# Self and cross attention on eight cores: late transfers in three portions, a new order of all steps, and three instead of four matmuls per slot in the banded scores

## The chip, the cores and the metric

One Trainium2 chip, eight of its cores. Each core runs the same program on one batch element (data parallel, nothing is exchanged). The metric is the device time of the slowest core in microseconds.

## The reference

Per batch element, x is [256, 128] and the context is [512, 128]; 16 heads of 8. L0 is a decoder layer: banded self attention (causal, window 64, with a bias that falls linearly with distance), cross attention over the context, a feed forward part of 512 with exact gelu; L1 is a second cross attention with RMS norms.

```python
i = jnp.arange(L)[:, None]; j = jnp.arange(L)[None, :]
mask = (j <= i) & (i - j < W)                      # W = 64
bias = slopes[:, None, None] * (j - i)
sa = _mha(x, x, swq, ..., mask, bias)
x = _layernorm(x + sa, g1, be1)
ca = _mha(x, mem, cwq, ..., None, None)
x = _layernorm(x + ca, g2, be2)
ff = gelu(x @ w1 + b1) @ w2 + b2
x = _layernorm(x + ff, g3, be3)
# L1: q = rmsnorm(x, g_q) Wq, k, v = rmsnorm(context, g_c) Wk, Wv; masked softmax over the context,
#     output Wo, residual, rmsnorm with g_out
```

## The kernel before, in words

Three attentions are called stages: A is self attention, B cross attention, C the second layer. The 256 queries are two tiles (t = 0, 1) of 128. The work is cut into some 190 steps, and the table ORDER (a string near the top) sets one order for all of them. A token such as `SA0.1@56+2` reads: step S (scores) of stage A, tile 0, part 1, with its result in PSUM banks 5 and 6 and two warm matmuls ahead of it. Each engine walks through the same table and does its share, so a step that moves in the table moves on every engine. Semaphores that count filled and emptied banks tie the engines together.

Steps of a stage: K, Q, V are the projections; X the maxima of the scores (VectorE reduces them, line 743 and in stage A line 738), M brings the negated maxima into the queries, S the scores (line 450 in stage A, 469 in B and C) with the exponential on ScalarE (line 678), P the weighted values (line 491), R the copy of their sum (line 632), D the division, W a transpose, O the output projection, N the norm. XT, CT are transposes, QS spreads the queries' bf16 parts (line 564, it needs the constant sel), H and BO small bias products, CN the norm of the context, T, U, F, G, Y the feed forward part, WF and LW fold gains into weights on GpSimd. The heads' scores in B and C are bf16 products of three parts of each fp32 number; K's parts are split on GpSimd (lines 1000 to 1004), written to DRAM by SP (line 314) and read back stacked (line 321). The first maxima of stage B wait for them (k_stacked, k_extra). Warm matmuls (line 375, on a tile of zeros) only keep TensorE at work.

In stage A the keys of a tile of queries are three blocks of 64: two halves of queries, each against its own and the previous block. fp32 matmuls appear in the trace as two passes, each with a weight load. The scores are computed with keys in the partitions, in PSUM halves of 64 rows: per slot (4 of them) and group (2) four matmuls of 64 columns. Two bf16 matmuls per half with the constant band mask the rest.

SP issues nearly all transfers. After the first five it waits for the second maxima of stage A to be filled, then issues at once: two extra rows tensors for the stacked K of stage B (2 x 128 KB), last (384 KB: the weights of stage C and the output projections), sel (768 KB), rows (ten vectors broadcast to all partitions, 640 KB). Then come K's parts. Behind the last weighted values of stage A come feed (512 KB), and the extra rows of stage C.

Of the kernel before, what the change touches and what calls it, by code (L numbers as in the profile page):

```python
# [18 lines left out]
P = 128  # L19
# [44 lines left out]
KA@6+7 QA@2 VA@3 XA0.1@01 XA0.0@45 VZC CTB@6 XA1.1@23 KB@1 MA0@6 XA1.0@45 SA0.0@23 LWC SA0.1@56 WFB MA1@2 PA0.0 HB@0  # L64
CN PA0.1 PA0.2 PA0.3 BO@1 RA0 DA0@6+2 SA1.0@23 WA0@4 SA1.1@01 OA0@5 PA1.0 NA0 PA1.1 CTC@4 PA1.2 PA1.3 RA1 XTB0@2 DA1@4
QB0@3 WA1@1 OA1@5+4 NA1 QSB0.0@3 KC@2 xB0.1@56+1 XB0.0@01+1 XTB1@4 QB1@2+3 QSB0.1@6 XB0.2@45 VB@0 QSB1.1@2+1 XB0.3@30
mB0.0@1 QSB1.0@6 xB0.5@34 SB0.1@01+2 xB0.4@56 mB0.1@2 XB0.7@34 SB0.0@01+1 XB0.6@56+1 SB0.3@23 mB0.2@4 xB1.0@01+2
SB0.2@23 xB1.1@56 PB0.0 SB0.5@01 SB0.4@23 MB0.3@4 PB0.1 XB1.3@56 SB0.7@01 XB1.2@23 SB0.6@45 PB0.2 xB1.4@01 mB1.0@6 WFF
PB0.3 xB1.5@23 RB0 SB1.1@45 MB1.1@0 HF@1 DB0@6 SB1.0@23 XB1.7@01 WB0@4 SB1.2@56 SB1.3@23 MB1.2@4 OB0@0 SB1.5@56
SB1.4@01 NB0 xB1.6@23+1 PB1.0 TB0@6 UB0@4+2 MB1.3@6 SB1.6@23+3 FB0@6 GB0 SB1.7@01 PB1.1 PB1.2 PB1.3 YB0 RB1 XTC0@0  # L70
DB1@2 QC0@5 WB1@2 OB1@6+1 QSC0.0@1 QSC0.1@3 NB1 xC0.0@01 TB1@4 xC0.1@23+1 UB1@6+1 XC0.2@01 XC0.3@52 mC0.0@4+2 FB1@6
GB1 SC0.0@45+2 SC0.1@01+1 YB1 VC@6 xC0.5@45+2 xC0.4@23+2 XTC1@1 QC1@0+3 mC0.1@5 PC0.0 xC0.7@23 xC0.6@01 SC0.2@45
QSC1.0@6+1 SC0.3@23 MC0.2@5 QSC1.1@4 xC1.1@01 SC0.5@56 xC1.0@23+1 mC0.3@4 SC0.4@01 XC1.2@56 PC0.1 XC1.5@01 mC1.0@2+1
SC0.7@56 xC1.3@34 PC0.2 XC1.4@12 SC0.6@56 SC1.0@34+1 SC1.1@01 MC1.1@2 XC1.6@56 PC0.3 SC1.2@23 xC1.7@01 SC1.3@56
MC1.2@4+1 PC1.0 RC0 SC1.4@01 SC1.5@23 MC1.3@5+1 DC0@4+1 SC1.7@56 SC1.6@01 PC1.1 PC1.2 WC0@3 PC1.3 OC0@0 RC1 DC1@5+1
NC0 WC1@3+1 OC1@0+1 NC1
# [81 lines left out]
def one_batch(nc, a, out, plan):  # L158
    STEPS, ACT_AT, DVE_AT, SPLIT_AT = plan.steps, plan.act_at, plan.dve_at, plan.split_at
    RAW_AT, BEFORE = plan.raw_at, plan.before  # L160

    with ExitStack() as ctx:
# [6 lines left out]
        def sems(name, n):  # L169
# [38 lines left out]
        ident, marks = sb("ident", [P, P]), sb("marks", [P, 3 * P], BF16)  # L208
# [3 lines left out]
        identb, band, first_band = (marks[:, i * P:(i + 1) * P] for i in range(3))  # L212
# [9 lines left out]
        bob, b2b, gam, bet = rows[:, 0:2, :], rows[:, 2, :], [rows[:, 3 + i, :] for i in range(4)], \  # L222
            [rows[:, 7 + i, :] for i in range(3)]
# [19 lines left out]
        feed_loaded, rows_loaded, mask_loaded = sem("feed_loaded"), sem("rows_loaded"), sem("mask_loaded")  # L243
# [58 lines left out]
        def _(sp):  # L302
# [6 lines left out]
            def stack_k(s):  # L309
# [8 lines left out]
                for half in range(2):  # L318
                    for g in range(2):
# [30 lines left out]
        def _(pe):  # L350
# [80 lines left out]
            def own_scores(step):  # L431
# [65 lines left out]
            def fill(step):  # L497
# [22 lines left out]
                elif name in ("Q", "K", "V"):  # L520
# [19 lines left out]
                    else:  # L540
                        for c in range(4):
                            src = x_pad[:, c * BLK:c * BLK + P] if s == "A" else ctxT[s][:, c * P:(c + 1) * P]
                            mm = nc.tensor.matmul(dst[:, c * P:(c + 1) * P], src, w_of[s][2], start=True, stop=True)  # L543
# [23 lines left out]
                elif name == "M" and s == "A":  # L567

                    need(dve_emptied, max(DVE_AT["X", s, t, i] for i in range(2)) + 1)
# [135 lines left out]
        def _(dve):  # L705
# [103 lines left out]
            def last_layer_norm(t, dst):  # L809
                at, steps, i = NORM_AT["F"], norm_steps[t], 2  # L810
                dve.wait_ge(rows_loaded, 16)
# [342 lines left out]
```

## Time and profile before

| | us |
|---|---|
| time, median of 3 runs | 119.13 (117.95 to 119.14) |
| profiled execution | 119.27 |
| its span, slowest core (core 2) | 117.5 |
| spans of the eight cores | 110.7 to 117.5 |
| TensorE busy, core 2 | 103.8 (88%) |
| VectorE, ScalarE, GpSimd busy, core 2 | 73.9, 68.2, 48.1 |

The span runs from a core's first to its last instruction; the profiled execution's own time is 1.8 us longer. PE is TensorE's matmuls, PEld its weight loads, DVE VectorE, ACT ScalarE, POOL GpSimd, SP the engine that issues transfers; a q behind a name is its sequencer. "issue" in a chain of waits is time in which the engine waited for nothing that the profile shows. PEclk is the granted clock in tenths of 2.4 GHz.

### The profile page before, as it was taken

The numbers are of one execution on the slowest core, as the hardware profiler recorded it, in microseconds if no ns is written. First come the engines' busy times: TensorE is split into PE (matmuls) and PEld (weight loads), VectorE is DVE, ScalarE is ACT, GpSimd is POOL, SyncE is SP. The second block draws the span as 40 slices with busy tenths as digits, with TensorE's granted clock in tenths as the row PEclk, the third lists the DMA queues.
The fourth block names the chain that finished last, engine by engine and source line by source line (L and its number), as shares of the span: only waits on it lengthen the run. The fifth ranks groups of instructions, "written<-read, shape, count | busy, mean of one in ns | idle before, by whom it ended". The sixth has DMA issues, their size and how long they took to land.

```text
span 117.5 us, 3974 instructions; the slowest of 8 cores (110.7 to 117.5 us)
## 1 busy us (share of the span) xinstructions
PE 103.8 (88%) x1698; PEld 68.3 (58%) x1698; DVE 73.9 (63%) x159; ACT 68.2 (58%) x112; POOL 48.1 (41%) x131
## 2 busy tenths in 40 slices
PE   6999995699988997899997999789999989999930
PEld 2777674557866374356665668454656645567610
DVE  5747647230215799996988515569868899853151
ACT  2281433104332657698869996358874985989300
POOL 7996199760040593335520603034154231630011
PEclk9999999555579999999999999999999999999997
DMA  3847998192007407480000000000000000000000
GB/s 94 160 131 117 214 362 293 25 210 51 0 0 221 54 6 273 132 142 0 6 0 0 6 0 6 0 0 0 6 0 0 0 6 0 6 3 6 0 22 22
DMA packets 5969, 7.56 MB, mean 64 GB/s; under 512 B 688, under 2 KB 5312, under 8 KB 5952
## 3 DMA queue, kind: packets, MB, share of 16 engines
q1 hardware_dynamic: 5488, 7.10, 23.7%
q8 instruction: 13, 0.21, 0.8%
q10 hardware_dynamic: 432, 0.21, 0.6%
q14 instruction: 4, 0.03, 0.1%
q0 software_dynamic: 32, 0.00, 0.0%
HBM read 5.59 MB, written 1.70 MB: 62 GB/s over the span
## 4 chain that ended last, share of the span: by engine, by line
PE 57%; DVE 24%; issue 8%; POOL 5%; ACT 3%; POOLq 1%; DVEq 0%
DVE negmax L743 16%; PE pv L491 11%; PE ps L375 8%; PE ps L450 5%; PE ps L469 5%; PE ps L397 4%; PE ps L425 4%; POOL rs L970 3%; PE ps L543 2%; PE ps L577 2%; PE ps L602 2%; PE ps L539 2%; PE ps L588 2%; PE ps L438 1%; PE ps L585 1%
## 5 line engine op out<-in xcount | busy, mean ns | idle before, releaser
L678 ACT ACTIVATE probs<-ps 128x1024 f32<-128x1024 f32 x36 | 35.4, 1024 | 12.8 <-PE ps L450 8.6
L743 DVE TENSOR_REDUCE negmax<-ps 128x1 f32<-128x512 f32 (+1 forms) x46 | 38.8, 893 | 2.9 <-PE ps L397 2.6
L491 PE MATMUL pv<-probs,vp 128*32 128x128 f32 (+1 forms) x640 | 20.9, 278 | 2.3 <-issue 2.3
L375 PE MATMUL ps<-idle 128*128 128x512 bf16 x56 | 19.6, 422 | 1.8 <-DVE idle L706 1.0
L970 POOL TENSOR_TENSOR rs<-ms,minushalf 128x1 f32<-128x1 f32 x10 | 5.6, 565 | 33.9 <-DVE ms L796 24.1
L491 PEld LDWEIGHTS pv<-probs,vp 128*32 128x32 f32 x640 | 16.3, 118 | 5.5 <-issue 4.4
L375 PEld LDWEIGHTS ps<-idle 128*128 128x128 bf16 x56 | 5.7, 111 | 6.8 <-issue 2.7
L675 ACT ACTIVATE qst<-ps,cols 128x512 bf16<-128x512 f32 x8 | 5.5, 688 | 3.8 <-PE ps L564 3.7
L684 ACT CAST qst<-ps 3x256 bf16<-3x256 f32 x16 | 5.7, 359 | 2.5 <-PE ps L577 2.3
L738 DVE TENSOR_REDUCE mz<-ps 128x8 f32<-128x1024 f32 x4 | 4.9, 1226 | 3.3 <-PE ps L425 3.2
L564 PE MATMUL ps<-qs,sel 128*128 128x128 bf16 x96 | 6.7, 219 | 0.2 <-DVE qs L772 0.2
L879 DVE TENSOR_TENSOR y<-ps,res 128x128 f32<-128x128 f32 x6 | 1.7, 290 | 8.0 <-PE ps L588 6.0
L955 POOL TENSOR_SCALAR mcap<-negmax 128x4 f32<-128x4 f32 x8 | 1.9, 237 | 11.3 <-DVE negmax L743 11.2
L469 PE MATMUL ps<-qst,kstB 64*128 64x128 bf16 x128 | 6.0, 218 | 0.5 <-ACT probs L678 0.3
L450 PEld LDWEIGHTS ps<-qz,kz 32*64 32x64 f32 x256 | 5.6, 176 | 1.2 <-issue 1.2
L450 PE MATMUL ps<-qz,kz 32*64 32x64 f32 x256 | 6.3, 266 | 0.0
L397 PE MATMUL ps<-kstC,qst 64*128 64x512 bf16 x32 | 6.0, 384 | 0.3 <-ACT probs L678 0.2
L397 PE MATMUL ps<-kstB,qst 64*128 64x512 bf16 x32 | 6.2, 385 | 0.1
L564 PEld LDWEIGHTS ps<-qs,sel 128*128 128x128 bf16 x96 | 5.8, 98 | 0.7 <-DVE qs L772 0.4
L469 PE MATMUL ps<-qst,kstC 64*128 64x128 bf16 x128 | 5.8, 218 | 0.4 <-DVE negmax L743 0.2
L632 ACT COPY raw<-pv 128x256 f32<-128x256 f32 x6 | 2.2, 372 | 6.8 <-PE pv L491 6.8
L469 PEld LDWEIGHTS ps<-qst,kstB 64*128 64x128 bf16 x128 | 3.8, 94 | 3.4 <-ACT probs L678 0.9
(143 smaller groups left out, 170.1 us busy)
## 6 DMA issues: line engine op xcount, KB each, us to landing
sel<-in_c_sel_dram SPq DMA_DIRECT2D x1, 768.0 KB, 7.0
kstB<-k_parts_B SPq DMA_DIRECT2D x4, 192.0 KB, 4.5
kstC<-k_parts_C SPq DMA_DIRECT2D x4, 192.0 KB, 3.9
rows<-in_vectors_dram SPq DMA_DIRECT2D x1, 640.0 KB, 8.2
feed<-in_feed_dram SPq DMA_DIRECT2D x1, 512.0 KB, 5.4
cross<-in_last_dram SPq DMA_DIRECT2D x1, 384.0 KB, 5.1
k_parts_B<-ksB SPq DMA_DIRECT2D x1, 384.0 KB, 6.5
k_parts_C<-ksC SPq DMA_DIRECT2D x1, 384.0 KB, 3.0
```

The source lines that it names most:

```text
L375: nc.tensor.matmul(dst.rearrange("p (a b) -> p a b", b=P), idle[:, :], idle[:, :].rearrange("p (o b) -> p o b", o=1).to_broadcast([P, 4, P ...
L397: nc.tensor.matmul(both[g], q[half_rows(g), n, :], k[half_rows(g), n, :], start=True, stop=True).then_inc(dve_filled, 1)
L450: mm = nc.tensor.matmul(dst[BLK * half:BLK * half + BLK, g, at:at + BLK], kz[rows, j, key:key + BLK], qz[rows, t, j, c * BLK:c * BLK + BLK ...
L469: mm = nc.tensor.matmul(dst[:, g, c * P:(c + 1) * P], k[half_rows(g), n, c * P:(c + 1) * P], q[half_rows(g), n, :], start=(c == 0), stop=( ...
L491: mm = nc.tensor.matmul(pv[32 * j:32 * j + 32, t, dst:dst + n], vp[i][:, 2 * t + c if s == "A" else c, 4 * quad + j, :], probs[t][:, src:s ...
L564: mm = nc.tensor.matmul(dst[:, j * P:(j + 1) * P], sel[:, 4 * n + j, part, :], qs[:, t, part, :], start=(j == 0 and part == 0), stop=(j == ...
L675: ins = nc.scalar.activation(qst[t][:, 4 * n:4 * n + 4, :], src.rearrange("p (l q) -> p l q", q=P), ACT.Identity, bias=one_rows)
L678: ins = nc.scalar.activation(probs[t][:, n * 1024:(n + 1) * 1024].rearrange("p (g n) -> p g n", g=2), src, ACT.Exp, scale=SCALE)
L684: ins = nc.scalar.copy(qst[t][mine, 2 * n:2 * n + 2, :], src[mine, 0:2 * P].rearrange("p (l q) -> p l q", q=P))
L738: nc.vector.tensor_reduce(to.rearrange("p j (g c) -> p g j c", c=32)[:, :, :, 0], banks_of(step.key).rearrange("p g (j k) -> p g j k", j=S ...
L743: return nc.vector.tensor_reduce(dst[..., n:n + 1], src, AX.X, ALU.max, negate=True)
L970: nc.gpsimd.tensor_tensor(rs[:, t:t + 1], ms[:, t:t + 1], minushalf[:, 0:1], ALU.pow).then_inc(power_done[t], 1)
```

## The change

Three edits. First, the transfers behind the first five are let go in three portions: last and the first four vectors at the second maxima; sel and the extra rows at the first scores of stage A; the other six vectors behind feed. The vectors are reordered so that the first four are those that are needed first, the one semaphore becomes two, and the product that needs a late vector moves on GpSimd behind feed. Second, the banded scores: the middle block of keys serves both column halves, so it takes one matmul of 128 columns instead of two of 64; for that the odd 64-row blocks lie in the other half of PSUM, with a turned mask and V's odd chunks computed in two halves, swapped. Third, ORDER is replaced as a whole.

```diff
-KA@6+7 QA@2 VA@3 XA0.1@01 XA0.0@45 VZC CTB@6 XA1.1@23 KB@1 MA0@6 XA1.0@45 SA0.0@23 LWC SA0.1@56 WFB MA1@2 PA0.0 HB@0
+KA@5+8 QA@4 VA@6+1 VZC XA0.1@01 XA0.0@34 XA1.1@56 MA0@4 XA1.0@01 SA0.0@56 CTB@3 CN MA1@2 HB@5+1 KB@4 SA0.1@23 SA1.0@01
...
-        identb, band, first_band = (marks[:, i * P:(i + 1) * P] for i in range(3))
+        identb, band, first_band, turned_band = (marks[:, i * P:(i + 1) * P] for i in range(4))
...
-            sp.wait_ge(dve_filled, DVE_AT["X", "A", 0, 1] + 1)
-            load_extra(sp, "B")
-            sp.dma_start(cross[:, 3 * P:], a["last"]).then_inc(last_loaded, 16)
-            sp.dma_start(sel[:, :, :, :].rearrange("p l i n -> p (l i n)"), a["c_sel"]).then_inc(sel_loaded, 16)
-            sp.dma_start(rows[:, :, :], a["vectors"].rearrange("(o v) d -> o v d", o=1).to_broadcast([P, 10, D])
-                         ).then_inc(rows_loaded, 16)
+            def load_rows(first, last, loaded):
+                sp.dma_start(rows[:, first:last, :],
+                             a["vectors"][first:last, :].rearrange("(o v) d -> o v d", o=1
+                                                                   ).to_broadcast([P, last - first, D])
+                             ).then_inc(loaded, 16)
+
+            sp.wait_ge(dve_filled, DVE_AT[own_steps["X"][1]] + 1)
+            sp.dma_start(cross[:, 3 * P:], a["last"]).then_inc(last_loaded, 16)
+            load_rows(0, 4, rows_first)
+            sp.wait_ge(act_filled, ACT_AT[own_steps["S"][0]] + 1)
+            sp.dma_start(sel[:, :, :, :].rearrange("p l i n -> p (l i n)"), a["c_sel"]).then_inc(sel_loaded, 16)
+            load_extra(sp, "B")
             stack_k("B")
             sp.wait_ge(pv_done, BEFORE["R", "A", 1, 0]["P"])
             sp.dma_start(feed[:, :], a["feed"]).then_inc(feed_loaded, 16)
+            load_rows(4, 10, rows_rest)
             load_extra(sp, "C")
...
                 for c in range(2):
                     for g in range(2):
                         nc.tensor.matmul(dst[:, g, :].rearrange("p (j c q) -> p c j q", c=2, q=BLK)[:, c],
-                                         band_of(t, c)[half_rows(g), :],
+                                         (turned_band if c == 1 else band_of(t, 0))[half_rows(g), :],
...
-                    for c in range(2):
-                        for half in range(2):
-                            key = (2 * t + c + half) * BLK
-                            for g in range(2):
-                                rows = group_rows(2 * n + g)
-                                at = j * P + c * BLK
-                                mm = nc.tensor.matmul(dst[BLK * half:BLK * half + BLK, g, at:at + BLK],
-                                                      kz[rows, j, key:key + BLK],
-                                                      qz[rows, t, j, c * BLK:c * BLK + BLK],
-                                                      start=False, stop=(j == SLOTS - 1 and c == 1),
-                                                      skip_group_check=True)
+
+                    for block, first, last in ((0, 0, BLK), (1, 0, P), (2, BLK, P)):
+                        half, key = block % 2, (2 * t + block) * BLK
+                        for g in range(2):
+                            rows = group_rows(2 * n + g)
+                            mm = nc.tensor.matmul(dst[BLK * half:BLK * half + BLK, g, j * P + first:j * P + last],
+                                                  kz[rows, j, key:key + BLK], qz[rows, t, j, first:last],
+                                                  start=False, stop=(j == SLOTS - 1 and block > 0),
+                                                  skip_group_check=True)
...
+                            if s == "A" and c % 2 == 1:
+                                for half in range(2):
+                                    first = (c + 1 - half) * BLK
+                                    mm = nc.tensor.matmul(to[BLK * half:BLK * half + BLK, :],
+                                                          x_pad[:, first:first + BLK], w_of[s][2], start=True,
+                                                          stop=True)
...
+    turned_band = np.roll(band, BLK, 1)
```

TensorE before, from the second maxima of tile 1 on (line 425 is a maxima group, 539 cross attention's K, 571 the maxima's transpose for the queries, 450 a scores group, 491 weighted values):

```order
L425 MATMUL ps<-kz,qz 64x128 x16
L539 MATMUL ps<-ctxTB,cross 128x512
L571 MATMUL ps<-ident,mz 128x128 x4
L408 MATMUL ps<-marks 64x512 x4
L425 MATMUL ps<-kz,qz 64x128 x16
L438 MATMUL ps<-marks 128x4x64 x4
L450 MATMUL ps<-qz,kz 64x64 x32
L438 MATMUL ps<-marks 128x4x64 x4
L450 MATMUL ps<-qz,kz 64x64 x32
L571 MATMUL ps<-ident,mz 128x128 x4
L491 MATMUL pv<-probs,vp 32x64 x8
```

And the same place after, from inside the first scores group (line 458) to the start of the second; 525 is the context's transposes, 546 cross attention's K:

```order
L458 MATMUL ps<-qz,kz 64x128 x2
L458 MATMUL ps<-qz,kz 64x64 x4
L458 MATMUL ps<-qz,kz 64x128 x2
L458 MATMUL ps<-qz,kz 64x64 x2
L525 MATMUL ps<-ident,cin 128x128 x4
L587 MATMUL ps<-ident,mz 128x128 x4
L384 MATMUL ps<-idle 128x512
L564 MATMUL ps<-cols,cross 128x1
L546 MATMUL ps<-ctxTB,cross 128x512
L447 MATMUL ps<-marks 128x4x64 x4
```

The context's transposes and K went from ahead of the first scores to behind them, and one warm matmul came in between; the scores now are groups of 64 and 128 columns.

GpSimd before, around the split of cross attention's K (lines 1000 to 1004) and the norm of the context (1009, 1011):

```order
L1000 TENSOR_TENSOR krB<-krB,ksB 128x512
L1002 CAST ksB<-krB 128x512
L1004 TENSOR_TENSOR ksB<-krB,ksB 128x512
L926 TENSOR_SCALAR w_last<-cross,cols 128x128 x3
L931 TENSOR_SCALAR kmask<-kmu 1x512
L908 TENSOR_SCALAR w_fold<-cross,cols 128x128
L1009 TENSOR_TENSOR crs<-cms,minushalf 128x4
L1011 TENSOR_TENSOR cn<-cin,crs 128x512
```

After (1017 to 1021 is the split, 1026 and 1028 the norm):

```order
L1026 TENSOR_TENSOR crs<-cms,minushalf 128x4
L1028 TENSOR_TENSOR cn<-cin,crs 128x512
L1017 TENSOR_TENSOR krB<-krB,ksB 128x512
L1019 CAST ksB<-krB 128x512
L1021 TENSOR_TENSOR ksB<-krB,ksB 128x512
L924 TENSOR_SCALAR w_fold<-cross,cols 128x128
L992 TENSOR_TENSOR res<-x,bo 128x128 x2
```

The norm of the context now stands ahead of K's split.

## Rows read from the trace of the kernel before

**Rows 1.** The cores of the profiled execution: span, mean granted clock.

```profile
core 1: 110.7 us, clock 0.998
core 2: 117.5 us, clock 0.935
...
core 5: 111.9 us, clock 1.000
...
core 7: 111.6 us, clock 0.987
```

**Rows 2.** The page of core 2: busy totals, then granted clock and DMA by slice.

```profile
PE 103.8 (88%) x1698; PEld 68.3 (58%) x1698; DVE 73.9 (63%) x159; ACT 68.2 (58%) x112; POOL 48.1 (41%) x131
...
PEclk9999999555579999999999999999999999999997
DMA  3847998192007407480000000000000000000000
```

**Rows 3.** Windows of core 2: busy time (instructions) by engine, clock, DMA share, GB/s.

```profile
25.00:30.00 5.00, 5.00 (x127) 3.67 (x129) 0.55 (x2) 1.18 (x2) 1.20 (x3) 0.50 0.44 76
```

**Rows 4.** The same window of core 7.

```profile
25.00:30.00 5.00, 4.28 (x143) 3.33 (x139) 1.75 (x7) 3.06 (x6) 1.60 (x4) 1.00 0.42 74
```

**Rows 5.** Chain of waits of core 2: start us, duration us, what.

```profile
13.76 1.03 PE ps L425 x32
...
15.12 1.09 PE ps L450 x64
...
19.24 2.35 issue
...
25.79 1.91 PE ps L450 x64
...
39.87 2.41 DVE negmax L743 x3
```

**Rows 6.** Chain of waits of core 7.

```profile
19.06 2.08 issue
...
30.45 0.86 PE ps L375 x4
...
34.03 2.41 DVE negmax L743 x3
...
79.18 1.09 PE ps L543 x8
```

**Rows 7.** Chain of waits of core 1.

```profile
18.54 1.58 issue
```

**Rows 8.** The page of core 2, section 3: instruction packets, MB, share of engines.

```profile
q8 instruction: 13, 0.21, 0.8%
```

**Rows 9.** Timeline of core 7: start us, duration us, engine, line, operation.

```profile
18.96 1.02 DVE L891 MEMSET mparts<- 128x512 uint32 x2
...
14.19 1.15 POOL L1000 TENSOR_TENSOR krB<-krB,ksB 128x512 f32<-128x512 f32 x1 [3.39 <-ACT krB L665]
...
22.45 1.04 POOL L1011 TENSOR_TENSOR cn<-cin,crs 128x512 f32<-128x512 f32 x1
...
21.52 2.63 SPq L321 DMA_DIRECT2D kstB<-k_parts_B  x4
...
35.14 1.16 POOL L1000 TENSOR_TENSOR krC<-krC,ksC 128x512 f32<-128x512 f32 x1
...
41.29 2.69 SPq L321 DMA_DIRECT2D kstC<-k_parts_C  x4
```

**Rows 10.** The page of core 2, section 6: size and us to landing.

```profile
sel<-in_c_sel_dram SPq DMA_DIRECT2D x1, 768.0 KB, 7.0
kstB<-k_parts_B SPq DMA_DIRECT2D x4, 192.0 KB, 4.5
...
k_parts_B<-ksB SPq DMA_DIRECT2D x1, 384.0 KB, 6.5
k_parts_C<-ksC SPq DMA_DIRECT2D x1, 384.0 KB, 3.0
```

More of the change, by code:

```diff
@@ L69 @@
[L69 to L73, printed above, removed]
@@ L74 @@
[L74 to L76 removed]
+KA@5+8 QA@4 VA@6+1 VZC XA0.1@01 XA0.0@34 XA1.1@56 MA0@4 XA1.0@01 SA0.0@56 CTB@3 CN MA1@2 HB@5+1 KB@4 SA0.1@23 SA1.0@01
+PA0.0 PA0.1 PA0.2 PA0.3 WFB RA0 BO@5 DA0@6 WA0@3+1 OA0@4+1 SA1.1@12 PA1.0 PA1.1 CTC@0+1 NA0 PA1.2 PA1.3 RA1 LWC XTB0@2
+DA1@1 QB0@6 WA1@5+2 OA1@4 NA1 QSB0.0@2 KC@4 XB0.0@30 XTB1@6+2 xB0.1@12+1 QB1@3+1 QSB0.1@6 VB@4 xB0.2@01 QSB1.1@3
@@ new lines @@
+xB0.3@45 QSB1.0@6 xB0.5@23 mB0.0@0+1 xB0.4@56+1 SB0.1@01 mB0.1@2+1 XB0.7@34 SB0.0@01 xB0.6@56+1 SB0.3@23 mB0.2@4
+xB1.0@01 PB0.0 xB1.1@56 SB0.2@23 MB0.3@4+1 SB0.5@01 SB0.4@23 xB1.3@56 PB0.1 SB0.7@01 xB1.2@23 SB0.6@56 PB0.2 xB1.4@01
+mB1.0@4 xB1.5@23 PB0.3 RB0 SB1.1@45 MB1.1@0 HF@1 DB0@6 SB1.0@23 XB1.7@10 WB0@4+1 SB1.2@56 WFF MB1.2@2 SB1.3@34 OB0@1
+SB1.5@56 NB0 SB1.4@01+1 XB1.6@32 PB1.0 TB0@6 UB0@3+1 MB1.3@6+1 SB1.6@01+2 FB0@6 GB0 SB1.7@45 PB1.1 PB1.2 PB1.3 RB1 YB0
+XTC0@0+1 DB1@3 QC0@4+1 WB1@0 OB1@2+1 NB1 QSC0.0@0 xC0.0@23+2 TB1@6+2 xC0.1@45 xC0.2@01+1 UB1@2 QSC0.1@6 xC0.3@45
@@ L77 @@
+MC0.0@0 FB1@2 SC0.0@34+1 VC@0+1 SC0.1@12+3 GB1 YB1 xC0.5@56 XTC1@0+3 xC0.4@23 QC1@4+2 mC0.1@6 PC0.0 xC0.7@23 SC0.2@45
+xC0.6@01 QSC1.0@6 SC0.3@23 MC0.2@5 QSC1.1@4 xC1.1@01 SC0.5@56 XC1.0@23+1 mC0.3@4+2 SC0.4@01 XC1.2@56+2 PC0.1 xC1.5@01
+XC1.3@34 mC1.0@2 SC0.7@56+1 PC0.2 XC1.4@12 SC0.6@56 SC1.1@01 SC1.0@34 MC1.1@2 XC1.6@56 PC0.3 xC1.7@01 RC0 SC1.2@23
+SC1.3@56 MC1.2@4 PC1.0 SC1.4@12 SC1.5@34 MC1.3@0 DC0@6 SC1.6@12 PC1.1 SC1.7@34 PC1.2 PC1.3 RC1 WC0@5 DC1@3+1 OC0@4
+WC1@0+3 OC1@5+1 NC0 NC1
 """
@@ L160, in one_batch @@
     RAW_AT, BEFORE = plan.raw_at, plan.before
+    own_steps = {name: [s.key for s in STEPS if (s.name, s.stage) == (name, "A")] for name in "XS"}
     with ExitStack() as ctx:
@@ L205, in one_batch @@
         minushalf, spare = sb("minushalf", [P, 8]), sb("spare", [P, 8])
-        ident, marks = sb("ident", [P, P]), sb("marks", [P, 3 * P], BF16)
+        ident, marks = sb("ident", [P, P]), sb("marks", [P, 4 * P], BF16)
         place = sb("place", [P, LQ])
@@ L221, in one_batch @@
         rows = sb("rows", [P, 10, D])
-        bob, b2b, gam, bet = rows[:, 0:2, :], rows[:, 2, :], [rows[:, 3 + i, :] for i in range(4)], \
-            [rows[:, 7 + i, :] for i in range(3)]
+        bob, b2b = rows[:, 0:2, :], rows[:, 4, :]
+        gam, bet = [rows[:, i, :] for i in (2, 5, 7, 9)], [rows[:, i, :] for i in (3, 6, 8)]
         kmu, kmask = sb("kmu", [1, LK], U8), sb("kmask", [1, LK], BF16)
@@ L242, in one_batch @@
         ctx_loaded, cross_loaded, last_loaded = sem("ctx_loaded"), sem("cross_loaded"), sem("last_loaded")
-        feed_loaded, rows_loaded, mask_loaded = sem("feed_loaded"), sem("rows_loaded"), sem("mask_loaded")
+        feed_loaded, rows_first, rows_rest, mask_loaded = (sem("feed_loaded"), sem("rows_first"), sem("rows_rest"),
+                                                           sem("mask_loaded"))
         k_extra = {s: sem(f"k_extra_{s}") for s in "BC"}
@@ L541, in fill @@
                         for c in range(4):
-                            src = x_pad[:, c * BLK:c * BLK + P] if s == "A" else ctxT[s][:, c * P:(c + 1) * P]
-                            mm = nc.tensor.matmul(dst[:, c * P:(c + 1) * P], src, w_of[s][2], start=True, stop=True)
+                            to = dst[:, c * P:(c + 1) * P]
+                            if s == "A" and c % 2 == 1:
[4 more added lines that the diff above has]
+                                                          stop=True)
+                            else:
+                                src = x_pad[:, c * BLK:c * BLK + P] if s == "A" else ctxT[s][:, c * P:(c + 1) * P]
+                                mm = nc.tensor.matmul(to, src, w_of[s][2], start=True, stop=True)
                 elif name == "H":
@@ L567, in fill @@
                 elif name == "M" and s == "A":
+                    need(ident_loaded, 16)
                     need(dve_emptied, max(DVE_AT["X", s, t, i] for i in range(2)) + 1)
@@ L810, in last_layer_norm @@
                 at, steps, i = NORM_AT["F"], norm_steps[t], 2
-                dve.wait_ge(rows_loaded, 16)
+                dve.wait_ge(rows_rest, 16)
                 nc.vector.scalar_tensor_tensor(z[:, t, :], y[:, t, :], bag[:, t, 0:1], gam[i], ALU.subtract, ALU.mult
@@ L843, in _ @@
                     if name == "BO":
-                        dve.wait_ge(rows_loaded, 16)
+                        dve.wait_ge(rows_first, 16)
                         nc.vector.tensor_tensor(bo2[:, :, :], src[:, 0:2 * D].rearrange("p (i d) -> p i d", d=D), bob,
@@ L913, in fold_feed @@
                 nc.gpsimd.tensor_scalar(w1_fold[:, :], w1, gain_cols[:, 1:2], None, ALU.mult).then_inc(fold1_made, 1)
+                pool.wait_ge(rows_rest, 16)
+                nc.gpsimd.tensor_tensor(res_bias[:, 1, :], bet[1], b2b, ALU.add).then_inc(res_bias_made, 1)
             def bias_columns():
@@ L1066, in shape_constants @@
     c["c_ident"] = np.eye(P, dtype=np.float32)
+    turned_band = np.roll(band, BLK, 1)
     c["c_marks"] = np.concatenate([np.eye(P, dtype=np.float32).astype(bf)] + [np.concatenate([b, b])
-                                  for b in (band, first_band)], 1)
+                                  for b in (band, first_band, turned_band)], 1)
     c["c_extra"] = np.zeros((ROW_X, LK), bf)
@@ L1134 @@
     given["feed"] = np.concatenate([w1] + list(w2.reshape(FF // P, P, D)), 1)
-    given["vectors"] = np.stack(take("L0_xattn_sbo", "L0_xattn_cbo", "L0_xattn_b2", "L0_xattn_g1", "L0_xattn_g2",
-                                     "L0_xattn_g3", "L1_xattn_g_out", "L0_xattn_be1", "L0_xattn_be2",
-                                     "L0_xattn_be3"))
+    given["vectors"] = np.stack(take("L0_xattn_sbo", "L0_xattn_cbo", "L0_xattn_g1", "L0_xattn_be1", "L0_xattn_b2",
+                                     "L0_xattn_g2", "L0_xattn_be2", "L0_xattn_g3", "L0_xattn_be3",
+                                     "L1_xattn_g_out"))
     given.update(shape_constants())
```

7 lines of the change are left out of this document (1 added, 6 removed).

## The prediction

> **What bounds the kernel now.** I read the view of the cores first [rows 1]. The reader is to see that the eight cores run one program and end apart: cores 1 and 5 at 110.7 and 111.9 us with a granted TensorE clock of 0.998 and 1.000, core 7 at 111.6 with 0.987, core 2 at 117.5 with 0.935. The time of a run is that of the slowest core: 119.27 us for the profiled execution, which is core 2's 117.5 and 1.8 around it; the median shown is 119.13, so the sum can be made against this execution. Next comes the page of core 2 [rows 2]: TensorE is busy 88% of the span, VectorE and ScalarE about 60%; one stretch, slices 8 to 12 of 40 (20.6 to 35 us), has half the clock; and just ahead of it, in slices 5 to 7 (12 to 20.6 us), the DMA engines are 80 to 90% busy or more. The windows [rows 3] give the same in numbers: the clock is 0.50 at 25 to 30 us (the lower of its two levels, 1.2 for 2.4 GHz) with TensorE busy all the time, while core 7 [rows 4] keeps 1.00.
>
> The chain of waits of core 2 [rows 5] says what came first: at 19.24 us TensorE stands 2.35 us for "issue", that is, for nothing the profile shows, in the middle of a group of matmuls (the weighted values of self attention). Core 7 does so at 19.06 for 2.08 us and core 1 at 18.54 for 1.58 [rows 6, 7]: the same instruction on all, whatever the clock. A wait for data would show a releaser. I take it for a wait for instructions: the page has 13 packets of kind "instruction" with 0.21 MB [rows 8], 16 KB each, and TensorE has 1698 weight loads and 1698 matmuls [rows 2], so about 260 of its instructions to a packet; counted in the program's order (an fp32 matmul is two passes, each with its weight load) the stall stands behind some 700 of them. The packet has to pass the DMA engines just when they are full: sel and the rows are issued behind the second self maxima (near 10 us), and sel took 7.0 us to land [rows 10].
>
> The Trainium skill (Runtime: NRT & Kernel Launch, "Instruction fetch mechanics") has blocks of 16 KiB, 256 instructions, which agrees with the packets. But it also states that TensorE's memory holds 2048 instructions and that crossing a block is mostly hidden; by that rule 700 instructions in is no place for a fetch stall, the 2 us have another cause, and no transfer that is moved touches them (rival 3 below).
>
> What the clock then costs is read by comparing cores: the first three maxima of cross attention start at 39.87 us on core 2 and 34.03 on core 7 [rows 5, 6], 5.8 us apart, and the ends differ by as much (117.5 and 111.6). So the whole excess of the slow cores is made between 19 and 35 us. A group of 64 score matmuls shows it: 1.09 us at 15.12, 1.91 at 25.79 [rows 5].
>
> **The change, part by part.**
>
> *Late transfers in three portions.* Before, 256 + 384 + 768 + 640 KB are issued in one row after the second self maxima, then K's parts (768 KB). After: the same signal releases only 384 + 256 KB (last, four rows of vectors); the first self scores release sel and the extra rows of K (1024 KB); six rows of vectors go behind feed. I place the steps by durations of core 7. The first self scores are filled near 15.0 us, and by my count the block that was late is asked for at about the same point, when 640 KB issued 5 us earlier are through (sel's own 768 KB took 7.0 us among 2 MB [rows 10]). So the packet meets empty engines, and it is needed later too: the new order puts cross attention's context transposes, K and a bias column ahead of the last two self scores, so that instruction 700 comes near 20 us. **The stall goes: -2.1 us** (ends: 0, if it isn't the fetch, and -2.8 on no better evidence than that core 2 had 2.35). What is late next: the following block, asked for at 20 us and needed 250 instructions later, near 25; K's stores run then, at half load, so I leave it at nothing.
>
> *Clock.* With the stall gone I expect no core to fall: cores 1 and 7 kept 1.00 through 1.6 and 2.1 us of it [rows 4, 6, 7], and the longest wait left in that stretch is the divide, transpose and output projection of tile 0, which now stand alone on TensorE (in the old order a scores group of 1.1 us lies between them): about 0.9 us in pieces, with two warm matmuls among them. **-5.8 us on the slowest core** (ends: 0 and -5.8).
>
> *Three matmuls instead of four.* Per slot and group two 64-column matmuls with the same keys become one of 128; 64 passes of 64 columns become 32 of 64 and 16 of 128, as many columns. Is it count or columns that costs? Maxima with 32 passes of 128 columns take 1.03 us, scores with 64 passes of 64 take 1.09 [rows 5]: columns, nearly alone. So a quarter fewer instructions is worth 0.06 us of 1.09 per group at most by this row, four groups: **-0.2 us** (ends: -1.1, a quarter of four times 1.09, if time goes by count, and +0.5, if the long one on one half of the array holds back the short ones on the other). 128 fewer instructions also put the block borders elsewhere. V pays for it with two more matmuls, four passes (its odd chunks have their halves swapped): 8 such passes take 1.09 us [rows 6], so 0.5 if the halves don't run side by side and 0 if they do. Two more warm matmuls stand before the first maxima, 0.86/4 = 0.2 us each [rows 6]. Together **+0.5 us** (ends +0.4 and +1.0).
>
> *The new order of self attention's end.* What lay under the two late scores is now partly exposed (0.9 us, above); some of it comes back, as tile 0's norm is then made earlier and its transpose has nothing to wait for. By estimate **+0.4** (0 to +0.9). Per path, then: -2.1 - 0.2 + 0.5 + 0.4 = **-1.4 at the first cross maxima**, 34.03 to about 32.6 on core 7.
>
> *K of cross attention goes later.* This is the step to watch. Before, GpSimd starts to split K at 14.19 us and the four stacked loads are issued at 21.52 [rows 9]. Now K's matmul is behind the first scores and GpSimd has the context's norm ahead to do, which itself waits for VectorE. The last self maxima are reduced near 15.2 us by my placing, and from VectorE's first instruction of that pair of steps to GpSimd's last it was 18.96 to 23.49 [rows 9], 4.5 us: the split starts near 19.7. From there to the loads was 7.3 us under full DMA engines and 6.2 for the last layer (35.14 to 41.29 [rows 9]); I take 6.2, as the engines are emptier: 25.9. Four loads are issued in some 2.7 us [rows 9] and take about 4.5 each [rows 10], side by side: landed near 31, a little earlier than the 31.8 at which the first cross maxima want them. Nothing lost, but with no more than a microsecond to spare (ends: early, 0; late, +1.3, with 7.3 in place of 6.2 and feed, which is let go near 27.5, sharing the engines).
>
> *The rest.* marks is 32 KB longer: I price it at nothing, since the engines were far from full in the first slice [rows 2]. The bias row that GpSimd adds after feed has 30 us. Warm matmuls go from 56 to 59, of which two are counted. TensorE is busy 88% already [rows 2]; the new order there has the same work, with tens of neighbours exchanged. I can't price that from rows: **0, with ends -1.5 and +1.5**.
>
> **Sum.** Core 2: 117.5 - 5.8 - 1.4 = 110.3. The slowest of the undisturbed cores was 0.3 over core 7: 110.5, and with 1.8 around it 112.3 us.
>
> **Rivals.**
> 1. *The stall goes, yet a core still falls to half the clock.* For it: after the stall core 2 stayed low for more than 10 us though TensorE was fully busy [rows 2, 3], so a short cause has a long effect, and the new order leaves waits of 0.9 us between groups of small matmuls; of eight cores one is enough. Against: cores with 2 us of waiting kept their clock. Price 1.5 to 5.8 us on 112.3: 113.8 to 117.5, say 115.
> 2. *K's parts land late.* The maxima wait, VectorE's row of maxima starts late by 0 to 1.3 us: up to 113.6.
> 3. *The change doesn't do what it says: the stall stays*, being no matter of DMA or because the block is late at its new place too. Then so do the clock's fall and its scatter, and only 0.3 us of scores less the additions is left: 118 to 119.5, say 119.
> 4. *Slower.* One mechanism: the K path of rival 2, but with stores as slow as before and loads that share the engines with feed, the six rows and the last layer's extra rows (1152 KB, let go at 27.5 us). The first store took 6.5 us to land in this layer and 3.0 in the last one [rows 10], and with 6.5 again the loads land near 34.5 to 35: TensorE waits 3 us with nothing but warm matmuls, which is more than the 2.35 us after which core 2 fell. Then 112.3 + 3 + 5.8 = 121. It decides from a landing near 33.5 on, when the wait passes 2 us.
>
> **How the numbers follow.** Forecast 0.55 (111 to 113.5). Rival 1: 0.2. Rival 2: 0.1. Rival 3: 0.09, one third of it below 117.9. Rival 4: 0.06. About 1% is what a measurement of this kernel can tell from no change: 1.2 us, so 117.9 and 120.3 are the borders. Faster: 0.55 + 0.2 + 0.1 + 0.03 = 0.88, of which I hold back 0.03 for an order that turns out worse behind 35 us: 0.85. Same 0.08, slower 0.07. The range goes from the forecast with the rest's good end, 110.4, to rival 1's bad end, 117.4.
>
> **What would show it.** Right: no "issue" of over 1 us in TensorE's chain before 25 us on any core; PEclk at full from 6 us to the end on all eight; spans within 2 us of each other; the scores group near 1.05 us with 48 passes; the first cross maxima at 32 to 33 us on every core. Wrong: an "issue" of 2 us at another place (the fetch only moved), a stretch of 5s in PEclk, or idle time before the first cross maxima released by the stacked K.

## The result, and the profile after

| | before | after |
|---|---|---|
| time, median of 4 runs each | 119.13 us (117.95 to 119.23) | 113.68 us (113.16 to 114.17) |
| ratio after / before, 95% interval | | 0.957 (0.948 to 0.967) |
| profiled execution | 119.27 us | 113.23 us |
| spans of the eight cores | 110.7 to 117.5 us | 109.9 to 111.4 us |

The changed kernel is 4.3% faster; 112.3 us was predicted, with 110.4 to 117.4 as the range. A second set of six runs of it (run 12 below) gave 113.16 us (112.99 to 113.89) against 118.97 beside it, 0.954 (0.949 to 0.959). A ratio is taken over those executions alone in which neither die's cores end over 1% later at a lower clock nor the whole lies over 1.5% above the fastest of its kernel; runs 1, 2, 3, 6, 8 and 9 have too few of them for a ratio. The scatter of [rows 1] is no matter of one execution: in all eleven of the kernel before beside run 12 the slowest core ended at 115.9 to 118.2 us, with a mean clock of 0.936 to 0.952.

The view of the cores after, which answers to [rows 1]:

```profile
core 0: 111.2 us, clock 0.991
core 1: 111.4 us, clock 0.990
core 2: 110.6 us, clock 1.000
core 3: 111.2 us, clock 0.991
core 4: 111.0 us, clock 0.990
core 5: 110.5 us, clock 0.995
core 6: 110.9 us, clock 1.000
core 7: 109.9 us, clock 0.999
```

The cores no longer end apart. The page after, of its slowest core (core 1), as [rows 2], [rows 8] and [rows 10]:

```profile
PE 99.7 (89%) x1641; PEld 63.5 (57%) x1641; DVE 73.9 (66%) x155; ACT 67.6 (61%) x110; POOL 47.7 (43%) x131
...
PEclk9999999999999999999999999999999999999996
DMA  2840455982999507380000000000000000000001
...
q8 instruction: 13, 0.21, 0.8%
...
sel<-in_c_sel_dram SPq DMA_DIRECT2D x1, 768.0 KB, 7.4
kstB<-k_parts_B SPq DMA_DIRECT2D x4, 192.0 KB, 4.4
...
k_parts_B<-ksB SPq DMA_DIRECT2D x1, 384.0 KB, 5.0
```

The 5s of slices 8 to 12 in [rows 2] are gone. The DMA engines' full stretch was slices 5 to 7; now slices 5 to 7 (11 to 19.5 us, "455") are half empty, and the full ones are 8 and 9 and 11 to 13.

The chain of waits of core 3 after (start us, duration us, what), as [rows 5, 6]:

```profile
0.98 3.59 PE ps L384 x8
4.57 0.85 PE ps L546 x2
...
14.40 1.23 DVE mz L754
17.86 0.60 DVE qz L869
18.92 1.08 PE ps L458 x32
20.32 1.08 PE ps L458 x32
21.39 1.03 PE pv L498 x64
...
33.98 1.11 DVE negmax L759 x2
```

Where [rows 5] had 2.35 us of "issue" inside the weighted values, they now run without a break (21.39, 1.03 us). The longest idle stretch of TensorE up to 30 us was 0.50 us on every core, the wait for VectorE's division. But the first cross maxima start at 33.98 here, and in the mean of the eight cores at 33.5, where the four undisturbed cores before (1, 4, 5 and 7) had 33.8: those gained little. From TensorE's first work on the self maxima to the first cross maxima it was 27.1 us on them (26.9 to 27.3) and is 25.75 now (26.3 on core 6); the self maxima themselves begin 1.1 us later (mean of the eight cores 6.65 before, 7.72 after).

The timeline of VectorE, core 3 after, shows a wait that the prediction did not have:

```profile
13.54 0.68 DVE L869 TENSOR_TENSOR qz<-ps,qz 128x512 f32<-128x512 f32 x1
14.40 1.23 DVE L754 TENSOR_REDUCE mz<-ps 128x8 f32<-128x1024 f32 x1 [0.18 <-PE ps L434]
15.68 1.03 DVE L907 MEMSET mparts<- 128x512 uint32 x2
16.62 0.23 DVE L742 CUSTOM_DVE_ANT_0 csq<-cin 128x128 f32<-128x128 f32 x1
...
17.78 0.69 DVE L869 TENSOR_TENSOR qz<-ps,qz 128x512 f32<-128x512 f32 x1
```

The second addition to the queries (line 869) stands behind 2.1 us of memsets and the context's norm, and the second scores group waits for the bank that it empties.

The timeline of core 7 after, GpSimd's split and SP's loads, as [rows 9]; and the chain of waits of core 6:

```profile
18.83 1.15 POOL L1017 TENSOR_TENSOR krB<-krB,ksB 128x512 f32<-128x512 f32 x1
...
23.66 1.78 SPq L323 DMA_DIRECT2D kstB<-k_parts_B  x4
```

```profile
22.54 2.84 DMA k_parts_B<-ksB
26.25 1.97 SPq L323
28.26 4.94 DMA kstB<-k_parts_B
33.72 1.25 DVE negmax L759 x2
```

Core 7 is the earliest: the split starts at 18.8 us there and at up to 20.3 on the others, 19.7 in the mean, and the loads are issued at 23.7 (26.4 on the latest core, which is core 4). On core 6 they land after TensorE is ready: it waits 1.0 us.

### The profile page after: what moved, and what is told of

Its sections match the earlier page's. It is cut to its first block, busy times and chain, and to the rows that moved or that the text cites. A ratio compares the mean times of both kernels' runs of the same rounds, so it can differ in the third digit from the quotient of the medians.

```text
span 111.4 us, 3857 instructions; the slowest of 8 cores (109.9 to 111.4 us)
## 1 busy us (share of the span) xinstructions
PE 99.7 (89%) x1641; PEld 63.5 (57%) x1641; DVE 73.9 (66%) x155; ACT 67.6 (61%) x110; POOL 47.7 (43%) x131
## 4 chain that ended last, share of the span: by engine, by line
PE 52%; DVE 25%; ACT 7%; issue 7%; POOL 6%; POOLq 1%; DVEq 0%
DVE negmax L759 10%; PE pv L498 9%; PE ps L384 7%; PE ps L406 6%; ACT probs L694 5%; PE ps L476 4%; PE ps L434 4%; POOL rs L988 4%; PE ps L458 3%; PE ps L579 3%; PE ps L593 2%; PE ps L604 2%; DVE qs L788 1%; PE ps L543 1%; PE ps L598 1%
## 5 line engine op out<-in xcount | busy, mean ns | idle before, releaser
L759 DVE TENSOR_REDUCE negmax<-ps 128x2 f32<-128x1024 f32 (+1 forms) x41 | 38.4, 984 | 2.2 <-PE ps L406 1.8
L384 PE MATMUL ps<-idle 128*128 128x512 bf16 x59 | 21.0, 420 | 1.4 <-DVE idle L722 1.0
L498 PE MATMUL pv<-probs,vp 128*32 128x128 f32 (+1 forms) x640 | 19.3, 264 | 0.1
L988 POOL TENSOR_TENSOR rs<-ms,minushalf 128x1 f32<-128x1 f32 x10 | 5.7, 571 | 26.9 <-DVE ms L812 17.0
L498 PEld LDWEIGHTS pv<-probs,vp 128*32 128x32 f32 x640 | 15.0, 109 | 2.8 <-issue 1.4
L869 DVE TENSOR_TENSOR qst<-ps,qst 128x256 bf16<-128x256 f32 x9 | 3.8, 418 | 3.5 <-PE ps L593 3.5
L476 PEld LDWEIGHTS ps<-qst,kstC 64*128 64x128 bf16 x128 | 3.8, 94 | 3.9 <-issue 1.3
L700 ACT CAST qst<-ps 3x256 bf16<-3x256 f32 x14 | 5.0, 360 | 1.6 <-PE ps L593 1.4
L914 POOL MEMSET vp<- 128x2048 f32 x3 | 5.6, 1859 | 0.0
L593 PE MATMUL ps<-marks,mparts 128*128 128x128 bf16 x32 | 4.5, 222 | 1.2 <-POOL mparts L982 0.9
```

Of the source, the lines that this page charges most:

```text
L384: nc.tensor.matmul(dst.rearrange("p (a b) -> p a b", b=P), idle[:, :], idle[:, :].rearrange("p (o b) -> p o b", o=1).to_broadcast([P, 4, P ...
L476: mm = nc.tensor.matmul(dst[:, g, c * P:(c + 1) * P], k[half_rows(g), n, c * P:(c + 1) * P], q[half_rows(g), n, :], start=(c == 0), stop=( ...
L498: mm = nc.tensor.matmul(pv[32 * j:32 * j + 32, t, dst:dst + n], vp[i][:, 2 * t + c if s == "A" else c, 4 * quad + j, :], probs[t][:, src:s ...
L593: mm = nc.tensor.matmul(dst[:, j * P:(j + 1) * P], mparts[t][:, 2 * n + j, :], identb, start=(j == 0), stop=(j == 1), skip_group_check=True)
L700: ins = nc.scalar.copy(qst[t][mine, 2 * n:2 * n + 2, :], src[mine, 0:2 * P].rearrange("p (l q) -> p l q", q=P))
L759: return nc.vector.tensor_reduce(dst[..., n:n + 1], src, AX.X, ALU.max, negate=True)
```

## The experiments

Every kernel was run with the kernel before on the same chip. "Stop" is an idle stretch of TensorE for which the profile names no releaser ("issue"), its instruction number counted in the program's order. Times are medians of all executions of a run. Where no ratio stands, a difference as small as the kernel before's own spread (116.59 to 119.75 us beside runs 1 to 3) says nothing. In four groups: each part alone (1, 2, 9), the clock (6), each part undone (3, 4, 8), and versions that might be better, with a control (5, 7, 10, 11, 12).

**1. The portions alone**, on the kernel before:

```diff
-            load_extra(sp, "B")
             sp.dma_start(cross[:, 3 * P:], a["last"]).then_inc(last_loaded, 16)
+            load_rows(0, 4, rows_first)
+            sp.wait_ge(act_filled, ACT_AT[own_steps["S"][0]] + 1)
...
+            load_extra(sp, "B")
```

> The kernel before with the three portions of transfers alone (old order, four matmuls). Theory (the 2 us are a wait for instructions whose packet stands behind full DMA engines): the old order asks for the block near 15.5 us, sel is let go only at 16, so the packet passes at once; the issue wait near 19 us shrinks from 1.6 to 2.8 us to under 1.0, and the clock holds on most cores: 113 to 115 us. Rival (the wait has nothing to do with DMA, or only fewer instructions and the new order cure it): the wait of 2 us stays, the clock falls on some cores, 118 to 119.5 us.

118.41 us (118.22 to 118.67), before beside it 119.29 (116.59 to 119.75). The stop at instruction 699 is gone from all eight cores, and one of 1.2 to 3.8 us stands at instruction 955 instead. The chain of waits of core 7, and its windows (columns as in [rows 3]):

```profile
19.15 0.81 PE pv L500 x48
23.62 3.16 issue
```

```profile
25.00:30.00 5.00, 3.21 (x86) 2.70 (x87) 0.93 (x4) 1.02 (x1) 0.17 (x1) 0.74 0.37 107
```

The portions do free the first packet, but in the old order sel and the extra rows then lie in the way of the next one, 256 instructions on. The clock fell on all eight cores (0.953 to 0.984).

**2. Three matmuls alone**, on the kernel before (the diff of the scores and of V above, nothing else):

> The kernel before with three matmuls per slot and group and the swapped halves of V alone. Theory: the transfers stay as they were, so the issue wait stays, at the same count of instructions and so about 64 instructions further on in the program, with 1.5 to 2.8 us, and the clock still falls on some cores; 118 to 120 us, the scores group at 1.08 instead of 1.09 us. Rival (fewer instructions are what cures it): wait gone, 113 to 115 us.

118.22 us (114.73 to 118.94). The stop stays at the same count, 699, though that is another place in the program: 1.1 to 2.4 us. The chain of waits of core 7:

```profile
20.33 2.39 issue
```

That it keeps its count and not its place in the work says what it waits for: instructions. No data or semaphore is tied to a count. The packets' own times in the traces say the same. In the kernel before, the packet for the block that begins at 699 starts to pass 2.8 to 4.0 us after TensorE has run instruction 443, which is one block ahead; in the changed kernel it is 0.3 to 1.3 us. In every stop at 699, 955 or 1211, in the kernel before and in runs 1, 2, 8 and 9, the instruction runs 1.2 to 1.7 us behind the end of its packet; in the changed kernel instruction 699 runs 3.6 to 4.4 us behind it, and nothing stops.

**9. The new order alone** (after, with four matmuls and all transfers at the second maxima):

```diff
             sp.wait_ge(dve_filled, DVE_AT[own_steps["X"][1]] + 1)
+            load_extra(sp, "B")
             sp.dma_start(cross[:, 3 * P:], a["last"]).then_inc(last_loaded, 16)
+            sp.dma_start(sel[:, :, :, :].rearrange("p l i n -> p (l i n)"), a["c_sel"]).then_inc(sel_loaded, 16)
             load_rows(0, 4, rows_first)
+            load_rows(4, 10, rows_rest)
-            sp.wait_ge(act_filled, ACT_AT[own_steps["S"][0]] + 1)
```

> The new order alone: four matmuls, whole chunks of V, and all late transfers issued at once at the second maxima. Fewer instructions ahead are gone again, and the engines are full: if the order by itself carries the cure, no issue wait over 0.6 us and 113 to 115 us; if it needs the smaller number of instructions or the portions, instruction 699 is reached before the late packet, an issue wait of 1 to 2 us shows near 20 us and some cores fall: 115 to 118.5 us.

118.01 us (115.89 to 119.49; before 118.97). Stops at 699 on all cores, 1.4 to 2.5 us, and at 1211 on four, 0.6 to 0.9 us. The chain of core 6, whose clock was 0.941:

```profile
19.26 2.52 issue
23.13 1.86 PE pv L499 x64
```

So the median lies 0.8% under the kernel before with the order alone, 0.7% with the portions and 0.9% with the matmuls, all three within what the kernel before scatters by itself, and all three changes together give 4.3%: each alone leaves the stop in place or moves it.

**6. What a stop costs.** After, with TensorE made to wait for the store of K's parts ahead of the first weighted values:

```diff
+                if (s, t, quad) == ("A", 0, 0):
+                    need(k_stored["B"], 48)
```

> The changed kernel with a wait put ahead of the first weighted values of self attention: TensorE waits there until K's parts of cross attention are stored (near 23.7 us, so some 2.5 to 3.5 us from 20 on). If waiting as such brings the clock down, whatever its cause, several cores show a granted clock of half for one or more stretches behind 22 us, as the kernel before did, and the slowest core is later by the wait and by 2 to 6 us of slow clock: 117 to 122 us, cores 4 us or more apart. If the clock's fall in the kernel before had another cause, the clock stays full and the cores lie within 2 us of each other: 115.5 to 117 us.

120.24 us (119.16 to 121.80). TensorE's waits on core 1, and its windows:

```profile
PE pv L500 <- DMA k_parts_B<-ksB: 4.2, 1, 4.2
```

```profile
22.00:29.00 7.00, 4.00 (x72) 3.15 (x73) 0.97 (x3) 0.37 (x1) 1.59 (x4) 0.52 0.66 169
```

The waits were 3.6 to 5.0 us, and every core had the lower clock, 1.2 GHz, for 6.8 us, from some point within the wait or just behind it on. From the self to the cross maxima it took 31.4 us in the mean (31.0 to 32.3) in place of 25.75. A wait for a transfer of data brings the clock down as the fetch stop does, so the fetch is not needed for it. These waits are longer than any stop before (1.6 to 2.8 us); for the shorter ones there is only the count over the profiled executions. Each of the 23 stops and waits of 2.3 us and more came with the lower clock, within it or up to 1.5 us behind it. Of those between 1.0 and 2.1 us some did (core 6 before, 2.03 us; cores 2 and 3 in run 2, 1.8) and some did not (core 5 before, 2.11). For how long differed: 3.4 us on core 6 before, 13.7 on core 2.

**3. The portions undone** (after, all transfers at the second maxima; as run 9, but with three matmuls):

> The changed kernel with all late transfers issued at once at the second maxima, as before (new order and three matmuls kept). Theory in which the portions alone carry the gain: the engines are full when the block is asked for near 15 us, the packet passes near 18.5 to 19 and the wait is back with 1 us or so near 21 us, and with it low clock on some cores: 116 to 119 us. Rival, the order carries it: instruction 700 comes 2 us later in the new order, which is enough for the late packet; no issue wait over 0.5 us, full clock, 113 to 114.5 us.

115.01 us (114.80 to 119.24). A stop of 1.05 us at 699 on core 5, and of at most 0.6 us on the others. The chain of core 5, the one whose clock fell (0.974):

```profile
20.84 1.05 issue
21.89 1.93 PE pv L497 x61
```

Over the eight cores the packet for 699 started to pass at 18.2 to 20.0 us, in the changed kernel at 14.4 to 16.5. Against run 9 the only difference is three matmuls for four. The scores take as long, but have a quarter fewer instructions, so that more of the work stands ahead of the block's edge: TensorE came up to instruction 699 at 18.9 to 20.3 us in run 9 and comes to it at 20.1 to 21.4 in run 12, which has no stop (some 0.4 us of the difference is the longer start). By about as much the stop shrinks. That is an effect of the count that the prediction named ("puts the block borders elsewhere") and did not price.

**4. Three matmuls undone** (after, with the four matmuls and whole V of before):

> The changed kernel with four matmuls per slot and group and V in whole chunks again (new order and portions kept). By my theory of columns the scores group goes from 1.08 to 1.09 us and V gets 0.1 to 0.4 us shorter; the 128 more instructions put the block border 64 or more instructions earlier in the program, so instruction 699 comes near 19.5 instead of 20.0 us on the quickest core, still behind the packet: no issue wait over 0.5 us and 113.3 to 114 us, no difference to the changed kernel. Rival (the matmul count matters, by time or by the fetch): slower by 1 us or more, with an issue wait at instruction 699 or 955.

113.16 us (112.42 to 115.29), 0.963 (0.952 to 0.975) of the kernel before. Not to be told from the changed kernel's ratio. In two of the six executions, though, one core ended at 113.0 and 113.5 us with a mean clock of 0.98, which none of the ten executions of the changed kernel shows; whether that is the four matmuls or chance is open. No stop at a block's edge; a scores group takes 1.09 us, with three matmuls 1.08; self to cross maxima 25.86 for 25.75.

**8. The old order with the transfers further back**: sel and the extra rows behind the last weighted values of tile 0, K's stores ahead of them.

```diff
             sp.dma_start(cross[:, 3 * P:], a["last"]).then_inc(last_loaded, 16)
+            load_rows(0, 4, rows_first)
+            store_k("B")
+            sp.wait_ge(pv_done, 4)
             sp.dma_start(sel[:, :, :, :].rearrange("p l i n -> p (l i n)"), a["c_sel"]).then_inc(sel_loaded, 16)
+            load_extra(sp, "B")
```

> The old order and four matmuls, with the portions cut otherwise: last and four vectors at the second maxima, K's stores, and sel and the extra rows only behind the first weighted values of self attention (near 20 us). Theory (each block of instructions must not be asked for while the engines are full): the blocks asked for near 15.5 and 18.6 us both pass, no issue wait over 0.6 us at instruction 699 or 955, full clock on all cores, and the old order gives 112.5 to 114.5 us, as the changed kernel does. Rival (the old order cannot be cured by transfers alone, since its small matmuls run through a block faster than a block can come): an issue wait of 1 us or more stays, 116 to 119 us.

116.80 us (114.61 to 117.86; before 118.22). Little at 699 (0.5 and 0.7 us on cores 3 and 6) and nothing at 955, but 0.9 to 1.6 us at 1211 on six of eight cores. The chain of core 4, whose clock fell:

```profile
28.58 1.64 issue
35.40 1.23 DVE negmax L756
```

699, 955, 1211: the stop goes to whichever block is asked for while the engines are full. Cores 5 and 7, which had none, went from the self to the cross maxima in 26.0 and 25.8 us: in this stretch the old order without a stop is as quick as the new one. The three portions with three matmuls in the old order were not run.

**5, 7. A shorter start.** One warm matmul fewer ahead of K and of V, with three (5) and with four matmuls (7):

```diff
-KA@5+8 QA@4 VA@6+1 VZC
+KA@5+7 QA@4 VA@6 VZC
```

> The changed kernel with the warm matmuls of the start as they were before: seven ahead of K, none ahead of V (nine and one less in all by two). Theory: the two run at the low clock, 0.43 us each, on the path of the first maxima; the first maxima start 0.4 to 0.9 us sooner and the whole ends 0.4 to 0.9 us earlier: 112.8 to 113.3 us. Rival: the first is hidden by the load that K waits for and the clock rises later without them, so nothing is won or the start gets longer: 113.7 us or more.

> Both edits together: four matmuls, whole chunks of V, the short start. If the additions of the start (mis-sized in my prediction, 1.1 instead of 0.5 us) are what separates forecast and measurement, the first maxima start 1.0 to 1.2 us sooner than in the changed kernel and the time is 112.3 to 113 us. If the fetch gets in the way because the same count of instructions is now reached sooner, an issue wait of 0.5 us or more shows at instruction 699 or 955 and the gain is lost.

Run 5: the self maxima begin at 7.17 us in place of 7.72 (but run 12, the changed kernel again, has 7.41), and the six runs scatter from 112.08 to 121.78, median 114.96, ratio 0.960 (0.940 to 0.980): not decided. In the two longest, 121.72 and 121.78 us, core 3 (in one of them core 5 too) ended near 120 us with a mean clock of 0.998, so that is not the clock; what it is stays open, as no trace of them is kept. Run 7: 113.75 us (112.25 to 114.84), 0.967 (0.953 to 0.980). Self maxima at 6.2 to 7.2 us; cores 1 and 3 then waited 1.3 us for the stacked K, and core 6 fell to the lower clock from 26.2 to 29.6 us with no stop or wait above 0.5 us ahead of it. The time shows no gain from the start.

**11. The context's norm behind K** (after, CN moved in the order), which frees the bank for the second scores earlier:

```diff
-SA0.0@56 CTB@3 CN MA1@2 HB@5+1 KB@4 SA0.1@23
+SA0.0@56 CTB@3 MA1@2 HB@5+1 KB@4 CN SA0.1@23
```

> The changed kernel with the norm of the context alone moved behind cross attention's K. Theory: as in the run before, the stacked K lands 0.5 to 0.8 us sooner and the second and third self scores start 0.2 us sooner; self maxima to cross maxima takes 25.4 to 25.6 instead of 25.75 us: 0.1 to 0.6 us quicker than the changed kernel beside it. Rival: no difference, or slower by the later norm.

**12. The changed kernel once more**, beside it:

> The changed kernel itself, unedited, as the yardstick of this chip and day for the three others: 113 to 114.5 us, no issue wait over 0.5 us, first maxima of self attention to first maxima of cross attention 25.7 to 26.3 us on every core.

112.95 us (112.66 to 113.22) against 113.16 (112.99 to 113.89); ratios to before 0.952 (0.947 to 0.957) and 0.954 (0.949 to 0.959). Self to cross maxima 25.63 for 25.75 us: the wait in VectorE's timeline above is worth 0.1 us, not the 2.1 that stand in it, since the next wait takes its place. A version that beats the changed kernel by its measurement was not found.

**10. All that looked better together** (four matmuls, shorter start, CN behind K):

> The changed kernel with four matmuls, whole V chunks, the short start, and the norm of the context behind cross attention's K instead of ahead of it. Theory: GpSimd splits K's parts 0.5 to 0.8 us sooner, so the wait of 1.4 us for the stacked K that cores 1 and 3 had in the run with four matmuls and the short start goes, and VectorE's 2.1 us for the norm no longer stand between the last self maxima and the queries; the kernel is 0.5 to 1.2 us quicker than the changed one, 112.3 to 113.2 us. Rival: K is not what limits these cores, and the context's transposes for the last layer now wait for the later norm: no difference, 113.2 to 114 us.

113.10 us (112.16 to 114.86), 0.951 (0.944 to 0.958): not to be told from run 12 beside it. The profiled execution was its longest and shows what was in the way there. The chain of waits of core 6:

```profile
21.38 2.87 DMA k_parts_B<-ksB
24.63 1.53 SPq L323
26.69 7.34 DMA kstB<-k_parts_B
```

Three cores waited for the stacked K (1.6, 2.0 and 2.8 us) where one did in the changed kernel, and core 6's clock fell after it: it ended at 113.1 us, the two quickest cores at 109.6.

## Why the prediction was right or wrong

**The stall as a matter of instructions: right, shown.** Runs 1, 2 and 8 move it by 256, 0 and 512 instructions. The Trainium skill (Runtime: NRT & Kernel Launch, "Instruction fetch mechanics") has blocks of 256 instructions; the traces agree. By the 2048 instructions and the mostly hidden crossings that the Trainium skill states there, rival 3 would have stood. Here the edges at 699, 955 and 1211 cost up to 2.8, 3.8 and 1.6 us when the DMA engines were full ahead of them, and nothing in the changed kernel.

**"The stall goes" by the portions and the new order together: right.** Run 1 shows that the portions alone don't do it, run 9 that the order alone doesn't. The margin is thin: sel is issued 0.44 us after TensorE has run instruction 443, one block ahead of the edge, on every core of the changed kernel; how much sooner it could go isn't shown. Without the portions, but with the other two changes (run 3), most of the gain stays in three of four executions (114.80 to 115.05 us; the fourth took 119.24). "What is late next: the following block [...] I leave it at nothing" held for this kernel only: in run 1 that block cost up to 3.8 us, where the first had cost up to 2.8.

**The clock: right, and nearly the whole gain.** -5.8 us on the slowest core was forecast. The undisturbed cores' mean span went from 111.4 to 110.85 us, 0.6 less; the slowest core's from 117.5 to 111.4, 6.1 less: 5.5 us came from the clock and the scatter between cores. That standing still brings the clock down is what run 6 shows, with waits longer than the stops; that stops of about 2 us do it on some cores and not on others is a count, and why one core falls and another doesn't stays open. Rival 1 (a core falls all the same) did not come in the ten executions of the changed kernel, but run 7's core 6 shows that it can.

**-1.4 us at the first cross maxima: wrong in size**, 0.3 us were found (33.8 us in the mean of the four undisturbed cores before, 33.5 in that of all eight after). Core 7 did come out at 32.66 for 32.6, but by luck, as it is the core that starts earliest; on the other seven the sign "32 to 33 us on every core" failed. Two terms were mis-sized. "V and two warm matmuls, +0.5": +1.1, beyond the +1.0 taken as its end (+0.75 with run 12 as the after). Up to 6.7 us a warm matmul takes 0.43 to 0.45 us (eight in 3.59, one alone, below), twice the 0.86 for four of [rows 6] by which I had priced them: two more are 0.85, not 0.4. V's passes now take 1.51 us for 1.17 (0.35 + 0.37 + 0.42 + 0.37). Taking the two warm matmuls out again gave back only 0.2 to 0.55 us (run 5 against run 12 and against the profile after), and some cores wait for a load there (core 2 in run 5 for 0.78 us from 4.5 on). The start of core 7's chain before, and of core 3's after:

```profile
0.98 3.17 PE ps L375 x7
...
5.85 1.17 PE ps L543 x8
```

```profile
6.28 0.43 PE ps L384
6.71 0.35 PE ps L558 x2
7.05 0.37 PE ps L553 x4
7.42 0.42 PE ps L558 x2
7.84 0.37 PE ps L553 x4
```

The second is the stretch from the self to the cross maxima: "-2.1 - 0.2 + 0.4" is -1.9, and -1.35 was measured. The scores are -0.1 of that, for -0.2 (run 4 against the changed kernel). The rest, -1.25 for -1.7, is the stall and the order together: the old order without a stop needs 25.8 to 26.0 us (run 8, cores 5 and 7) and with one of 1.6 to 2.1 us 27.1, which says that a stop of 2 us was worth 1.2 on the path and not 2.1, and that the order is worth nothing. But run 8 has its transfers elsewhere than before, so this split isn't shown, nor is why a stop should cost less than its length there. The bank that waits for VectorE was not in the working at all and is worth 0.1 (run 11).

**K of cross attention, "no more than a microsecond to spare": right.** Split at 18.8 to 20.3 us, 19.7 in the mean, for 19.7 forecast, loads issued at 23.7 to 26.4 for 25.9; core 6 waited 1.0 us, within the end of +1.3. Runs 7 and 10 show how this margin is used up when the start gets shorter: rival 4's wait of 3 us with a fall of the clock behind it came on core 6 of run 10 (2.8 us), at a much lower price than 121 us.

**Columns, not count: right** for the time of a group (1.08 and 1.09 us). The count's other effect, where a block's edge falls, was noted and left unpriced; with the portions no difference shows (run 4), without them it is up to 3 us (runs 3 and 9, four executions each on different chips).

**The rest at 0:** -0.3 from the first cross maxima to the end (77.6 to 77.3 us).

## What to carry to other kernels

Where TensorE stops for nothing at the same instruction on all cores, count its instructions: edges 256 apart, with full DMA engines ahead of them, mean late code. The cure here was to issue the bulk transfers just behind a request for the next block (sel 0.44 us behind it), not to make them smaller. Judge a change of order by where it puts these edges and by the slack of the next transfer, since a stop freed at one place came back at a later one (runs 1 and 8). A stop of 2 us costs far more than itself if the clock then falls on one core of eight (5.8 us between cores 2 and 7 before), as the slowest core is the time.

## What the runs showed of the hardware that was not expected

Instruction packets pass late while bulk data fills the DMA engines: 2.8 to 4.0 us behind instruction 443 before, 0.3 to 1.3 after. TensorE comes to the next block so soon that 2 MB issued in a row are enough to stop it. In run 9 a core's packet ended at 20.27 us and instruction 699 ran at 21.78 (core 6): 1.5 us lie between a packet's end and its first instruction. At the start TensorE takes twice as long for a warm matmul (0.43 to 0.45 us) as later (0.215), though the row of the granted clock reads full speed there: that row alone doesn't price the first 6.7 us. The clock can also fall without any long stop (run 7, core 6: TensorE 2.4 of 3.0 us busy ahead of it).
